# VectorE's per-chunk steps as single steps between a half's scan and its product

**Profiler page.** The page is one execution under the profiler, slowest core; times in us unless marked ns, Lnnn a source line. Parts: engine busy times, 40 slices in busy tenths (PEclk is TensorE's granted clock), DMA queues, the critical chain, the costliest instruction groups (busy, mean ns, idle before and its releaser), DMA issues. The chain is left out here.

```text
span 1753.8 us, 20749 instructions
## 1 busy us (share of the span) xinstructions
PE 1476.9 (84%) x5316; PEld 886.3 (51%) x5317; DVE 1336.2 (76%) x1536; ACT 877.0 (50%) x1926; POOL 1077.9 (61%) x634
## 2 busy tenths in 40 slices
PE   6878896988889697978979897797664999999997
PEld 4434453554445354544545454463342666666665
DVE  4599999999999999999999999999965222222222
ACT  2566566666655665656566665656511222222222
POOL 2476786887687688767767877668811333333333
PEclk9898998999889899989998998999876999999999
DMA  3413314131331413132131313214027343334332
GB/s 93 163 47 126 109 47 145 53 127 54 125 119 46 145 51 128 46 133 101 62 127 53 144 47 115 98 57 142 19 71 244 87 89 86 86 86 88 86 86 53
DMA packets 60432, 165.77 MB, mean 95 GB/s; under 512 B 17086, under 2 KB 29100, under 8 KB 60364
## 3 DMA queue, kind: packets, MB, share of 16 engines
q1 hardware_dynamic: 47642, 147.92, 24.7%
q0 software_dynamic: 12144, 16.13, 5.2%
q10 hardware_dynamic: 578, 0.99, 0.2%
HBM read 152.98 MB, written 12.03 MB: 94 GB/s over the span
## 5 line engine op out<-in xcount | busy, mean ns | idle before, releaser
L650 POOL TENSOR_TENSOR ring<-dtu,brep 128x1536 f32<-128x1536 f32 x191 | 657.6, 3447 | 264.0 <-DVE states L669 165.4
L681 PE MATMUL py<-ring,ident 128*128 128x384 f32 x1536 | 596.4, 537 | 133.8 <-ACT yg L694 109.9
L669 DVE TENSOR_TENSOR_SCAN states<-states,ring 128x768 f32<-128x768 f32 x384 | 673.6, 1754 | 17.2 <-issue 7.2
L681 PEld LDWEIGHTS py<-ring,ident 128*128 128x128 f32 x1536 | 310.8, 209 | 392.4 <-issue 138.3
L635 ACT ACTIVATE states<-dt_,aneg 128x376 f32<-128x376 f32 x768 | 406.3, 560 | 0.1
L671 DVE TENSOR_TENSOR ring<-states,crep 128x768 f32<-128x768 f32 x384 | 367.4, 957 | 13.2
L632 ACT ACTIVATE states<-zero_cols 128x16 f32<-128x16 f32 x384 | 70.7, 184 | 409.2 <-DVE ring L671 406.1
L1500 DVE COPY yidx<-place 128x1 int32 (+1 forms) x56 | 8.5, 153 | 243.4 <-DMA out_tokens<-ys,yidx 243.3
L1427 POOL DMA_INDIRECT xs<-x_scratch,yidx x56 | 55.5, 991 | 213.2 <-DVE yweight L1506 164.5
L470 PE MATMUL pf<-xT,wxz 97*128 97x384 f32 (+1 forms) x384 | 151.4, 535 | 26.8 <-ACT zs L485 25.9
L1454 PE MATMUL gu<-w,xsT 128*128 x440 | 155.0, 496 | 5.0 <-issue 4.4
(11 more groups left out here) (234 smaller groups left out, 1517.5 us busy)
## 6 DMA issues: line engine op xcount, KB each, us to landing
brep<-b_c_rows SPq DMA_DIRECT2D x64, 768.0 KB, 4.1
crep<-b_c_rows SPq DMA_DIRECT2D x64, 768.0 KB, 5.8
rest<-in_w_rest SPq DMA_DIRECT2D x55, 384.0 KB, 3.2
w<-in_w SPq DMA_DIRECT2D x8, 768.0 KB, 7.5
wd<-in_wd SPq DMA_DIRECT2D x8, 576.0 KB, 7.8
ptok<-in_p_tok SPq DMA_DIRECT2D x8, 384.0 KB, 7.2
pT<-in_p_T SPq DMA_DIRECT2D x7, 384.0 KB, 7.4
out_tokens<-h SPq DMA_DIRECT2D x8, 288.0 KB, 2.2
```

The source lines that it names most:

```text
L650: gp.tensor_tensor(ring[:, w % NRING], dtu[:, d, o, :].unsqueeze(1).to_broadcast([128, GN, T]), brep[:, ng], ALU.mult).then_inc(dbu_ok, 1)
L669: v.tensor_tensor_scan(h_in, h_in, x_in, 0.0, ALU.mult, ALU.add).then_inc(scan_ok, 1)
L681: mm = pe.matmul(py[:, 0:T], ident[:], ring[:, w % NRING, i, :], start=(ng == 0 and i == 0), stop=False)
```

**Timings so far.**

| what | us |
|---|---|
| VectorE busy, whole span | 1336.2 (76%) |
| VectorE busy from 200 to 1227 us (chunks in steady state) | 989.8 of 1027 |
| TensorE, ScalarE, GpSimd busy in the same stretch | 867.8, 631.7, 781.8 |
| scans of a half, whole span | 384 of 1754 ns each |
| products of a half, whole span | 384 of 957 ns each |
| one chunk after another, by the start of the first phase step (549.60, then 704.34) | 154.7 |
| VectorE from 300 to 1200 us, idle before a scan for ScalarE's decay | 6.1 in 10 waits |
| the same, idle before a scan with no releaser shown ("issue") | 7.2 in 3 waits |
| the same, idle before out01_add for TensorE (L717) | 2.4 in 1 wait |
| the same, idle before hmv, h_new, pmv, qmv, qmv for VectorE's own last result | 1.3, 1.2, 1.1, 0.8, 0.8 |

**Task.**

```python
h = concat([patch_embedding(x), text_embedding(tokens, age, position, segment)])
#   text: token_emb + alpha_age * cos(age * w + b) + alpha_abs * sin(position * w + b) + alpha_seg * seg_emb
def mamba(x):                      # once per direction, 384 channels, 16 states each
    u  = silu(conv(x @ in_w.T)); dt = softplus(...)
    h  = scan over time: h_t = exp(dt_t * A) * h_{t-1} + dt_t * B_t * u_t
    y  = sum over states of h_t * C_t + u * D
    return (y * silu(z)) @ out_w.T
h = h + layer_norm((mamba(fwd) + flip(mamba(bwd))) @ bm_out_w.T + b + layer_norm(h))
h = h + experts(layer_norm(h))     # top 2 of 8 by router logits
```

**Modification.** VectorE's grouped steps (patch statistics, phase reduction, embedding, step times, norm statistics) are split into single steps, and a unit's scan into its two halves. A second list with one place for each half holds most of these single steps: they stand between the half's scan and its product, where before they stood after both halves of a unit. Key 2w+i is the place of half i of unit w. ScalarE's sine step moves from the slot of unit 6 to that of unit 5, its embed_rs from unit 7 to unit 9, and TensorE's image projection from 7 to 6. The image part of the embedding comes after the text part. A few semaphore waits move with their steps. Instructions and their operands are the same.

```diff
@@ -211,7 +211,7 @@
 
-        fv = Steps(sem("front_dve"), "pstat paggr pneg res1 res2 res3 clamp img txt1 txt2 txt3 hstat haggr x1")
+        fv = Steps(sem("front_dve"), "pstat paggr pneg res1 res2 res3 clamp txt1 txt2 txt3 img hstat haggr x1")
         fp = Steps(sem("front_pool"), "scaled theta turn round")
...
@@ -387,33 +397,45 @@
             act.preload_act_table_set("natural_log_exp_and_others")
             act.activation(resid[:, :, :, D - 1:D], theta[:, :, :, D - 1:D], ACT.Copy).then_inc(fa.sem, 1)
 
-        def dve_embed(v, c):
+        def dve_txt1(v, c):
+            v.wait_ge(fa.sem, fa.after("lin", c))
+            v.wait_ge(rows_in, 64 * c + 64)
+            wait(v, fv.sem, fv.after("x1", c - 1))
+            wait(v, hb_next_ok, c)
+            for t in range(2):
+                o = v.scalar_tensor_tensor(h_new[:, 1 + t, :], resid[:, 0, t, :], am[:, 0:1], tok_rows[:, t, :], ALU.mult, ALU.add)
+            o.then_inc(fv.sem, 1)
+
+        def dve_txt2(v, c):
+            v.wait_ge(fv.sem, fv.after("txt1", c))
+            for t in range(2):
+                o = v.scalar_tensor_tensor(h_new[:, 1 + t, :], resid[:, 1, t, :], am[:, 1:2], h_new[:, 1 + t, :], ALU.mult, ALU.add)
+            o.then_inc(fv.sem, 1)
+
+        def dve_txt3(v, c):
+            v.wait_ge(fv.sem, fv.after("txt2", c))
+            for t in range(2):
+                o = v.scalar_tensor_tensor(h_new[:, 1 + t, :], seg_rows[:, t, :], alpha[:, 2:3], h_new[:, 1 + t, :], ALU.mult, ALU.add)
+            o.then_inc(fv.sem, 1)
+
+        def dve_img1(v, c):
             v.wait_ge(img_ps, c + 1)
             wait(v, fv.sem, fv.after("img", c - 1))
             v.wait_ge(fv.sem, fv.after("pneg", c))
             v.scalar_tensor_tensor(img_t[:], proj_sum[:], pneg[:], pq[:, 0:D], ALU.mult, ALU.add).then_inc(img_sb, 1)
+
+        def dve_img2(v, c):
             v.wait_ge(img_sb, c + 1)
             v.wait_ge(fa.sem, fa.after("rsp", c))
-            wait(v, fv.sem, fv.after("x1", c - 1))
-            wait(v, hb_next_ok, c)
             v.scalar_tensor_tensor(h_new[:, 0, :], img_t[:], prs[:, 1:2], proj_bias[:], ALU.mult, ALU.add).then_inc(fv.sem, 1)
-            v.wait_ge(fa.sem, fa.after("lin", c))
-            v.wait_ge(rows_in, 64 * c + 64)
-            for t in range(2):
-                o = v.scalar_tensor_tensor(h_new[:, 1 + t, :], resid[:, 0, t, :], am[:, 0:1], tok_rows[:, t, :], ALU.mult, ALU.add)
-            o.then_inc(fv.sem, 1)
-            v.wait_ge(fv.sem, fv.after("txt1", c))
-            for t in range(2):
-                o = v.scalar_tensor_tensor(h_new[:, 1 + t, :], resid[:, 1, t, :], am[:, 1:2], h_new[:, 1 + t, :], ALU.mult, ALU.add)
-            o.then_inc(fv.sem, 1)
-            v.wait_ge(fv.sem, fv.after("txt2", c))
-            for t in range(2):
-                o = v.scalar_tensor_tensor(h_new[:, 1 + t, :], seg_rows[:, t, :], alpha[:, 2:3], h_new[:, 1 + t, :], ALU.mult, ALU.add)
-            o.then_inc(fv.sem, 1)
-            v.wait_ge(fv.sem, fv.after("txt3", c))
-            for t in range(NT):
+
+        def dve_hstat(v, c):
+            v.wait_ge(fv.sem, fv.after("img", c))
+            for t in (1, 2, 0):
                 o = v.bn_stats(hst[:, t, :], h_new[:, t, :])
             o.then_inc(fv.sem, 1)
+
+        def dve_haggr(v, c):
             v.wait_ge(fv.sem, fv.after("hstat", c))
             wait(v, fa.sem, fa.after("lnh", c - 1))
@@ -584,14 +606,19 @@
 
         one_plus = xc[:].rearrange("p o b l -> p (o b) l")[:, :, KC:KC + L]
 
-        def dve_steps(v, c, d):
+        def dve_positive(v, c, d):
             e = 2 * c + d
             v.wait_ge(ds.sem, ds.after("ln", e))
             v.scalar_tensor_tensor(dt_[:, d], dtu[:, d], 0.0, dt_[:, d], ALU.max, ALU.add).then_inc(dv.sem, 1)
 
+        def dve_residue(v, c, d):
+            e = 2 * c + d
             v.wait_ge(ds.sem, ds.after("w", e))
             err = ea[:].rearrange("p o (b l) -> p (o b) l", l=L)
             v.scalar_tensor_tensor(err, one_plus, -1.0, err, ALU.add, ALU.subtract).then_inc(dv.sem, 1)
+
+        def dve_dt(v, c, d):
+            e = 2 * c + d
             v.wait_ge(dv.sem, dv.after("r", e))
             v.tensor_tensor(dt_[:, d], dt_[:, d], ea[:], ALU.subtract).then_inc(dv.sem, 1)
@@ -657,18 +684,23 @@
             v.wait_ge(brep_in[0], 16)
             v.tensor_tensor(ring[:, 0], dtu[:, 0, 0, :].unsqueeze(1).to_broadcast([128, GN, T]), brep[:, 0], ALU.mult).then_inc(dbu_ok, 1)
 
-        def dve_scan(v, c, w):
+        def dve_half_scan(v, c, w, i):
+            d, o, ng = unit(w)
+            U = U2 * c + w
+            if i == 0:
+                v.wait_ge(dbu_ok, U + 1)
+            h, x = states[i][:, 0:HALF * T], half_of(ring[:, w % NRING], i)
+            h_in, x_in = (h, x) if d == 0 else (h[:, ::-1], x[:, ::-1])
+            v.wait_ge(da_ok, 2 * U + i + 1)
+            v.tensor_tensor_scan(h_in, h_in, x_in, 0.0, ALU.mult, ALU.add).then_inc(scan_ok, 1)
+
+        def dve_half_product(v, c, w, i):
             d, o, ng = unit(w)
             e, U = 2 * c + d, U2 * c + w
-            v.wait_ge(dbu_ok, U + 1)
-            v.wait_ge(crep_in[ng], 16 * (e + 1))
-            for i in range(2):
-                h, x = states[i][:, 0:HALF * T], half_of(ring[:, w % NRING], i)
-                h_in, x_in = (h, x) if d == 0 else (h[:, ::-1], x[:, ::-1])
-                v.wait_ge(da_ok, 2 * U + i + 1)
-                v.tensor_tensor_scan(h_in, h_in, x_in, 0.0, ALU.mult, ALU.add).then_inc(scan_ok, 1)
-                v.wait_ge(scan_ok, 2 * U + i + 1)
-                v.tensor_tensor(x, h, half_of(crep[:, ng], i), ALU.mult).then_inc(hc_ok, 1)
+            if i == 0:
+                v.wait_ge(crep_in[ng], 16 * (e + 1))
+            v.wait_ge(scan_ok, 2 * U + i + 1)
+            v.tensor_tensor(half_of(ring[:, w % NRING], i), states[i][:, 0:HALF * T], half_of(crep[:, ng], i), ALU.mult).then_inc(hc_ok, 1)
 
         def pe_sum(pe, c, w):
...
@@ -1038,14 +1074,20 @@
 
 
 
-        FETCH = {10: ["load"], 14: ["pstat"], 19: ["phase"], 23: ["turns"]}
-        FRONT = {2: ["reduce"], 3: ["rows"], 6: ["sin"], 7: ["img", "embed", "embed_rs"], 9: ["x1"], 10: ["xT", "xT_out"]}
+        FETCH = {10: ["load"], 19: ["phase"], 23: ["turns"]}
+        FRONT = {3: ["rows"], 5: ["sin"], 6: ["img"], 9: ["embed_rs"], 10: ["xT", "xT_out"]}
         DIR = {-1: ["x01", "x01_out"], 0: ["x2", "conv0", "x2_out"], 1: ["conv0_out", "conv12"], 2: ["silu"],
                4: ["bc", "bc_out"], 5: ["bc_store", "dt01", "dt01_out"], 6: ["dt2"], 7: ["dt2_out"], 8: ["z01", "softplus", "plus"],
-               9: ["steps", "z01_out", "z2"], 10: ["z2_out"]}
-        BACK = {2: ["out01"], 3: ["out01_add"], 4: ["out2"], 5: ["out2_add"], 6: ["rs"], 7: ["h2_norm"], 11: ["h2"],
-                14: ["stat3"], 15: ["rs3"], 16: ["x3"], 18: ["x3T0"], 19: ["x3T0_out"], 20: ["x3T1"], 21: ["x3T1_out"],
-                22: ["router"], 23: ["logits"]}
+               9: ["z01_out", "z2"], 10: ["z2_out"]}
+        BACK = {2: ["out01"], 4: ["out2"], 6: ["rs"], 7: ["h2_norm"], 11: ["h2"],
+                15: ["rs3"], 16: ["x3"], 18: ["x3T0"], 19: ["x3T0_out"], 20: ["x3T1"], 21: ["x3T1_out"],
+                22: ["router"]}
+
+        BETWEEN_FETCH = {25: ["pst"], 26: ["paggr"], 27: ["pneg"]}
+        BETWEEN_FRONT = {4: ["res1"], 5: ["res2"], 7: ["res3"], 8: ["clamp"], 12: ["txt1"], 13: ["txt2"], 14: ["txt3"],
+                         15: ["img1"], 16: ["img2"], 17: ["hstat"], 18: ["haggr"], 20: ["x1"]}
+        BETWEEN_DIR = {19: ["positive", "residue"], 20: ["dt"]}
+        BETWEEN_BACK = {6: ["out01_add"], 10: ["out2_add"], 11: ["stat"], 12: ["aggr"], 29: ["stat3"], 30: ["aggr3"], 46: ["logits"]}
         KEEP = {5: ["keep"], 8: ["keep_x1"], 12: ["kept"]}
         TAKEN = NG
@@ -1056,10 +1098,12 @@
 
             slots = [[] for _ in range(U2)]
 
-            def put(stage, at, chunk, k):
+            between = [[] for _ in range(2 * U2)]
+
+            def put(stage, at, chunk, k, where=slots):
                 for w, names in stage.items():
-                    if 0 <= at + w < U2:
-                        slots[at + w] += [(s, chunk, k) for s in names]
+                    if 0 <= at + w < len(where):
+                        where[at + w] += [(s, chunk, k) for s in names]
 
             spread = [[] for _ in range(U2)]
             for d in range(2):
@@ -1080,27 +1124,36 @@
                         elif not first:
                             taken[w - U2].append((step, c - 1, (d, o)))
             put(DIR, 0, c, 1)
+            put(BETWEEN_DIR, 0, c, 1, between)
             if not first:
                 put(BACK, 0, c - 1, 0)
+                put(BETWEEN_BACK, 0, c - 1, 0, between)
             put(KEEP, 0, c, 0)
             if last:
                 slots[U2 - 1].append(("last_early", c, 0))
             if first:
-                put({0: FETCH[10] + FETCH[14] + FETCH[19] + FETCH[23]}, 0, 1, 0)
+                put({0: FETCH[10] + FETCH[19] + FETCH[23]}, 0, 1, 0)
```

(59 more changed lines are left out.)

**Outcome.** Change in run time: +6.0%.

The changed kernel takes 1864.6 us (median of 4 runs, 1862.4 to 1866.5) against 1757.7 us before: ratio 1.060, 95% interval 1.059 to 1.062, slower by 107 us. The prediction was 1777 us with 1752 to 1794: the direction was right, the size was not.

What follows compares the result with a forecast made beforehand. VectorE was taken to bound the steady chunks, busy 989.8 of 1027 us. The sum was 1757.7 - 39 (savings) + 33 (sine wait) + 28 (out01_add wait) - 3 (other waits) = 1777 us, range 1752 to 1794.

Steps and rivals of the forecast that it cites:

- savings of 39 us: VectorE, seven chunks: separating dependent neighbours saves 2.8 us at scan/product pairs and 2.7 us at chained steps per chunk.
- 3 us less of other waits: VectorE's other waits, about 6 us in all before the change, partly go: minus 3 us.
- the change removes no work: VectorE's steps: the change removes only dependent neighbours, no work; a dependent pair costs about 0.12 us more.
- The wait of txt1 for the sine: VectorE at txt1 arrives after about 2.1 us, ScalarE's sine needs 6.85: 4.7 us stall, seven times, 33 us.
- The wait of the first output addition for TensorE: VectorE's out01_add, placed earlier, stalls about 3.5 to 4.5 us for TensorE, seven times, about 28 us.
- The strongest way to the other side: TensorE and ScalarE drift ahead: out01_add wait vanishes, sine wait about 3 us; 39 saved against 21, about 1740 us.

**Why the prediction was wrong in its size.**

The prediction forecast a slower kernel, 1777 us, from savings of 39 us against two new waits of 33 and 28 us, with 3 us less of other waits. Measured were 1864.6 us, 88 us more: 59 us by steps that got longer, where the forecast had none, 24 us by waits (82 us instead of 58) and 4.5 us by savings.

The main cause of the 107 us is what the new places do to VectorE, in two parts: 82 us more of waits for ScalarE and TensorE, and 59 us of steps that got longer with the same operands, less 34.5 us that are put down to the savings. Undoing the second part alone (the long steps put behind the product of a unit's second half) gave 72 us back, to 1792.4 us; putting the waiting steps later alone gave 24 us, to 1840.8 us; both gave 88 us, to 1776.2 us. Of the 72 us, 59 are recorded lengths, and 20 are waits that went along with them, less some 7 us of lost savings.

**The step that failed: "the change removes no work", so steps keep their lengths.** The sum moved each step with the length that it had after a unit. GpSimd's 3.45 us ring product waits for the scan of a unit's first half, in both kernels; where GpSimd is not behind, it starts when that scan ends, which is just when a step between that scan and its product starts. In the changed kernel txt3 took 24.8 us in all instead of 6.4, the clamp 17.9 instead of 5.0, positive 37.8 instead of 25.3, x1 21.9 instead of 12.4 (three chunks of the seven have all of that, with a last x1 of 3.58 us instead of 0.37). Single pairs of the clamp went from 0.63 to 3.85 us, ending 0.2 us behind the ring product. In the kernel before, the steps stood after both halves, 3.5 us after that scan, where the ring product was over, or nearly: the old place was a gap between two users of something that they can't share. The clamp alone, moved in the kernel before, showed it: behind the scan of unit 4's first half it met only gathers (GpSimd was late) and the kernel took 1758.6 us; behind the scan of the second half it met the ring product and the kernel took 1779.6 us, with 3.95 us for a pair.

The Trainium skill, SBUF — State Buffer, section Who interferes with whom, states this: VectorE's second pair of SBUF ports is GpSimd's only one, and a VectorE instruction with two SBUF inputs (against a GpSimd instruction that reads SBUF), or a tensor_scalar in a two-port mode, holds or awaits it as an exclusive lock; whoever issues first has it for the whole instruction. The trace agrees for the ring product (3.85 us for a 0.63 us pair; of the pair it is the second clamp, which starts 0.09 us behind the ring product and takes 3.58 us, while the first, begun before it, takes 0.35). It also agrees in what was not touched: under one ring product from 612.57 to 616.01 the product of states and C, with one operand in PSUM, took 0.94 us at 612.66, and three statistics, which read one tensor, took 0.85 us at 615.18, no longer than elsewhere. GpSimd, then VectorE:

```profile
612.57 3.44 POOL L677 TENSOR_TENSOR ring<-dtu,brep 128x1536 f32<-128x1536 f32 x1 [5.50 <-DVE states L695]
```

```profile
612.66 0.94 DVE L703 TENSOR_TENSOR ring<-states,crep 128x768 f32<-128x768 f32 x1
...
615.18 0.85 DVE L818 BATCH_NORM_STATS2 qst<-h 128x6 f32<-128x192 f32 x3
```

The trace of the kernel before had the sign of it. res1 and res2 have the same shape, and res1 took 1.12 us at 704.34 where res2 took 0.96; GpSimd's ring product ran until 704.64. Six of the 16 positives took 1.88 to 2.28 us, each beside the end of a ring product, as the one at 670.66; the others took 1.35. The prediction passed over both. VectorE, then GpSimd, in the kernel before:

```profile
670.66 1.88 DVE L590 SCALAR_TENSOR_TENSOR dt_<-dtu,dt_ 128x1152 f32<-128x1152 f32 x1
...
704.34 1.12 DVE L362 SCALAR_TENSOR_TENSOR resid<-turns,theta 128x768 f32<-128x768 f32 x1
705.49 0.96 DVE L364 SCALAR_TENSOR_TENSOR resid<-turns,resid 128x768 f32<-128x768 f32 x1
```

```profile
701.19 3.45 POOL L650 TENSOR_TENSOR ring<-dtu,brep 128x1536 f32<-128x1536 f32 x1 [0.17 <-POOL dtu L643]
```

**The two waits that were forecast were right in place and nearly in size.** The wait of txt1 for the sine was put at 33 us and measured 37.3 us in seven chunks; the forecast did not have the 1.03 us that ScalarE itself waits there for TensorE. The wait of the first output addition for TensorE was put at 28 us more and measured 26.9 us more, both additions together. Both come from following one engine's order of steps from a common event, here a product, and comparing the two arrivals.

**Two more waits were missed, 25 us.** The logits copy, which stood behind the product of a chunk's last half, was moved to between scan and product of the half before it, and waits 12 us more for TensorE. And the scans wait 13 us more for decays, most of it 2.2 us a chunk at unit 16, behind ScalarE's SiLU with its two table loads (685.80 to 690.91). Before, VectorE did 2.9 us of statistics behind unit 14 while ScalarE ran it, and only two scans waited there (0.8 and 1.1 us); these now stand elsewhere. The prediction let the other waits shrink by 3 us instead.

**The savings were about right, as far as is known.** Forecast were 39 us; what the account leaves over is 34.5 us. From the start of a scan to the next instruction are 1.66 us where that one does not use the scan's result, and 1.79 us where it does. An unfilled first half costs 1.86 us in the changed kernel, and cost 1.79 before; its product now also has the wait for the C values, and no run takes that wait out alone. These 0.07 us in about half of the first halves are a cost that the forecast did not have.

**The strongest way to the other side, 1740 us by waits that vanish, did not come.** Waits that were taken away came back at the next dependent step: with the waiting steps later, the waits for the sine, the output projection, the decays and the logits together fell by 44 us instead of 75, and the waits for decays doubled from 19.9 to 39.9 us. With both repairs in and the clamp then moved from unit 4 to unit 3, where it met no ring product, 17.5 us less of clamp gave only 6.9 us of time, as the output additions waited 9.7 us more. Even with both repairs and the clamp well placed the kernel takes 1769.3 us, 0.65% over the kernel before: with 36.0 us for decays and 12.5 us for the output projection the waits of the account are 32 us longer than before, more than what the single steps save.

Left open: 7.2 us of idle time before three scans, with no releaser shown, at the start of a chunk in the kernel before are not in the changed one. Nothing here tells why.

**What to carry to other kernels.**

Before a step is moved on VectorE, look at what GpSimd runs at its new moment, and at how many operands the step has in SBUF: a step with two of them (or a tensor_scalar within SBUF) that begins while a GpSimd tensor_tensor runs takes as long as what is left of that instruction plus its own length. Where the step begins first, it is GpSimd's instruction that takes longer. Steps that read PSUM, or one tensor, can stand there. A group of steps at the end of a unit can be slack that another engine's burst uses; broken up, it saves 0.12 us a piece and uncovers waits of microseconds, so follow each dependent step's arrival on both engines, and count a removed wait only after the next wait behind it.

**What the runs showed of the hardware.**

- A VectorE instruction that has to wait for GpSimd's ring product is recorded as busy, not idle: 3.58 us for one clamp of 0.35 us, with no releaser. Only the mean of the group tells, or the ratio of the longest to the median (positive: 1.36 shortest, 2.21 median, 3.14 us longest).
- The one that begins first goes through, and GpSimd waits too. In the changed kernel res1 began at 585.35 and took 1.08 us, and the ring product that began beside it at 585.80 took 3.94 us instead of 3.44. In two of the seven chunks (269.35, 1110.38) both clamps kept their 0.35 us, as the second began together with the ring product, which then took 3.65 us. GpSimd:

```profile
585.80 3.94 POOL L677 TENSOR_TENSOR ring<-dtu,brep 128x1536 f32<-128x1536 f32 x1 [0.17 <-POOL dtu L670]
```

- GpSimd's other large tensor_tensor, the product of step time and u (L670, 1.0 us), does it as well: the second x1 of a chunk, beside it, took 1.05 us instead of 0.37, in the kernel before and in the changed one.
- Not every GpSimd instruction does it. Under GpSimd's tensor_scalar of the h2 norm (1.0 us each) two txt1 took 0.73 us, and two txt2 and two txt3 0.95 us each against 0.72 to 0.79 us (the first of them 0.62 us instead of 0.42, where it began within 0.1 us behind a tensor_scalar), as here in the kernel with both repairs, VectorE and GpSimd:

```profile
749.46 0.73 DVE L406 SCALAR_TENSOR_TENSOR h_new<-resid,am,tok_rows 128x192 f32<-128x192 f32 x2
750.23 0.95 DVE L412 SCALAR_TENSOR_TENSOR h_new<-resid,am,h_new 128x192 f32<-128x192 f32 x2
751.21 0.95 DVE L418 SCALAR_TENSOR_TENSOR h_new<-seg_rows,alpha,h_new 128x192 f32<-128x192 f32 x2
```

```profile
749.14 2.99 POOL L839 TENSOR_SCALAR h<-h,qmv,qrs 128x192 f32<-128x192 f32 x3
```

  The section of the Trainium skill's SBUF — State Buffer named above says of two SBUF inputs that they contend with a GpSimd instruction that reads SBUF, and that the later one fully blocks; here the full block is seen with the tensor_tensor alone, and the measurement decides.
- A gather's issue on GpSimd holds the clamp up by 0.2 us at most (0.61 us for the pair at 717.26, beside two of them; of the 14 clamps there two took 0.55 us). In the kernel with the clamp behind unit 3 the first gather took 1.81 us instead of 1.04 (from 716.66, the clamp pair from 717.59), but in the kernel with both repairs it took 1.82 us beside res3 alone, so the clamp is not shown to be the reason.
